# Expert tiles issued between the attention rounds, from a routing table that grows by chunks, and gates summed in two parts

### Which function is being tuned?

```python
x = _layernorm(x + _L0_attn_ref(x, ...), axis=-1)                  # state scan along the 64 tokens
x = _layernorm(x + _L0_xattn_ref(x, ctx_1024, ctx_1024, ...), axis=-1)
x = _layernorm(x + _L0_ffn_ref(x, ...), axis=-1)

# in the attention
log_fg = jax.nn.log_sigmoid(fg)
cs = jnp.cumsum(log_fg, axis=2)
log_D = where(ltr, cs - cs.T, -inf) + ig.T
max_log_D = jnp.max(log_D, axis=-1, keepdims=True)
D = jnp.exp(log_D - max_log_D)
C = (qh @ kh.T / sqrt(DH)) * D
normalizer = jnp.maximum(jnp.abs(jnp.sum(C, axis=-1)), jnp.exp(-max_log_D))
h = C / (normalizer + EPS) @ vh

# in the experts
logits = jnp.einsum('btd,de->bte', x, gate_w)
probs = jax.nn.softmax(logits, axis=-1)
expert_weights, expert_indices = jax.lax.top_k(probs, TOP_K)
for i in range(E):
    wi = jnp.where(expert_indices == i, expert_weights, 0.0).sum(-1)
    h = silu(x @ w1[i]) * (x @ w3[i])
    out = out + (h @ w2[i]) * wi[..., None]
```

### What was edited?

The 72 expert tiles are no longer one loop behind the attention. After each routed chunk VectorE extends the table: 1 slot after the first chunk, 8 after each of the next six, and the remaining 23 after the last; only rows in full tiles are handed out before the last chunk. Tiles 0 to 4 stand in the attention round numbered 3, and eight tiles in each of the rounds 4 to 8, placed between the steps of the round on every engine; tiles 45 to 71 follow the last round. Loops are written out, and the tiles use fewer PSUM banks (the product with w1, the product with w3, the transposed hidden rows and a bank shared by the transposed input and the output have one bank each). ScalarE now copies the transposed input, and it changes its function table by hand inside the rounds. The gates are summed in two parts, chunks 0 to 4 inside the last scan chunk and chunks 5 to 7 during rounds 1 to 3. Constants are made on GpSimd during the scan. The rounds read the first layer's output, and its transpose, in place instead of through copies, and the result of the attention is written in place.

```diff
-        NTAB = NTIL + 1
-        SPARE = NTAB - K2 * T // P
+        SPARE = NTIL + 1 - K2 * T // P
+        EARLY = (NCH - 2) * E + 1
+        LATE = NTIL - EARLY
...
+        def batch_of(i):
+
+            return NCH - 1 if i >= EARLY else (i + E - 1) // E
+
+        def first_tiles(c):
+
+            return range(E * (c - 3) - 3, E * (c - 3) + 1) if c >= 4 else range(0)
+
+        def second_tiles(c):
+
+            if c == 3:
+                return range(0, 5)
+            return range(E * (c - 2) - 7, E * (c - 2) - 3) if c >= 4 else range(0)
+
+        LAST_TILES = range(E * (NCH - 2) - 3, NTIL)
 
...
-            def load_x1(c, again=True):
-                if again:
-                    sp.wait_ge(z2_done, c)
...
+                                 c_blocks[:, c, b].rearrange("p (h e) -> p h e", h=H)).then_inc(values_loaded, 16)
+
...
+            def load_x(i):
+                b = batch_of(i)
+                sp.wait_ge(tab_done, b + 1)
+                row = sp.value_load(rowt[0:1, i:i + 1], min_val=0, max_val=E * REG + (SPARE - 1) * P)
+                sp.wait_ge(rows_sent[b % 2], 128 * (b // 2 + 1))
+                if b == NCH - 1:
+                    sp.wait_ge(zero_out, 16 * (E + 1))
+                if i >= 4:
+                    sp.wait_ge(xT_tr, i - 3)
                 close_wait(sp)
-                sp.dma_start(x2_all[:, ds(c * CH, CH)].rearrange("p (b d) -> p b d", b=TB),
-                             x2_st[:]).then_inc(x2_kept, 16)
-
-            load_m(0, again=False)
-            load_T(0, again=False)
-            load_v(0, again=False)
-            load_x1(0, again=False)
+                sp.dma_start(xin[:, i % 4], xg_dram[ds(row, P), 0:D]).then_inc(x_in[i % 4], 16)
+
...
+            for c in range(-1, NCH + 1):
+                if c == 3:
+                    for i in range(4):
+                        load_x(i)
+                ahead_of(first_tiles(c))
+                if c + 2 < NCH:
+                    load_heads(c + 2)
+                if c != 2 and c + 3 < NCH:
+                    load_m(c + 3)
+                ahead_of(second_tiles(c))
+                if c + 2 < NCH:
+                    load_v(c + 2)
+                if c == 2:
+                    store_m(1)
+                    load_m(c + 3)
...
+            def sum_gates(part):
+                lo, hi = (v * TB * H for v in GATED[part])
+                pe.wait_ge(lfg_done, part + 1)
+                pe.wait_ge(const_step, 7)
+                nc.tensor.matmul(pq[:, 0:hi - lo], tri[:], lfg[:, lo:hi], start=True, stop=True).then_inc(cs_made, 1)
+
+            def turn_g(part):
+                pe.wait_ge(g_made, part + 1)
+                nc.tensor.transpose(pq[:, 0:P], g_sb[:], ident[:]).then_inc(gT_made, 1)
+
+            def turn_m(part):
+                pe.wait_ge(m_ready, part + 1)
+                if part == 0:
+                    pe.wait_ge(h_done, STEPS * NCH)
+                nc.tensor.transpose((pq[:] if part else pa[:, 1])[:, 0:P], mrow[:, part], ident[:]).then_inc(mT_made, 1)
+
...
+            def up(i, stage):
+                pe.wait_ge(tab_done, batch_of(i) + 1)
+                eo = pe.value_load(eoff[0:1, i:i + 1], **offsets)
+                if stage == 0:
+                    pe.wait_ge(ffn_loaded, 32 * E + 16)
+                    pe.wait_ge(xT_cp, i + 1)
+                    if i:
+                        pe.wait_ge(sil_done, i)
+                    close_wait(pe)
+                    nc.tensor.matmul(pB[:, 0], xgT[:, i % 4], w1_flat[:, ds(eo, F)], start=True, stop=True).then_inc(up1_done, 1)
+                else:
+                    if i:
+                        pe.wait_ge(mul_done, i)
+                    close_wait(pe)
+                    nc.tensor.matmul(pB[:, 1], xgT[:, i % 4], w3_flat[:, ds(eo, F)], start=True, stop=True).then_inc(up3_done, 1)
+
+            def turn_h(i):
+                pe.wait_ge(mul_done, i + 1)
+                if i:
+                    pe.wait_ge(hT_cp, i)
+                for f in range(FB):
+                    last = nc.tensor.transpose(py[:, f * P:(f + 1) * P], hs[:, i % 2, f * P:(f + 1) * P], ident[:])
+                last.then_inc(hT_tr, 1)
+
+            def down(i):
+                eo = pe.value_load(eoff[0:1, i:i + 1], **offsets)
+                pe.wait_ge(hT_cp, i + 1)
+                pe.wait_ge(xT_cp, min(i + 5, NTIL))
+                if i:
+                    pe.wait_ge(y_cp, i)
+                close_wait(pe)
+                for f in range(FB):
+                    last = nc.tensor.matmul(pq[:, P:P + D], hT[:, i % 2, f * P:(f + 1) * P], w2_flat[:, ds(eo + f * D, D)],
+                                            start=(f == 0), stop=(f == FB - 1))
+                last.then_inc(dn_done, 1)
+
+            def expert_tile(i):
+                up(i, 0)
+                if i + 2 < NTIL:
+                    turn_x(i + 2)
+                up(i, 1)
+                if i >= 1:
+                    turn_h(i - 1)
+                if i >= 2:
+                    down(i - 2)
+
+            def expert_tiles(tiles):
+                for i in tiles:
+                    expert_tile(i)
+
...
+            for c in range(0, NCH + 1):
+                front, back = c + 1 < NCH, c >= 1
+                first, second = first_tiles(c), second_tiles(c)
+                if front:
+                    scores(c + 1, 0)
+                if c == 0:
+                    turn_x1(NCH - 1)
+                if c == 2:
+                    turn_g(1)
                 if back:
                     turn_x2(c - 1)
+                expert_tiles(first[0:1])
                 if front:
-                    scores(c + 1, range(0, 1))
+                    scores(c + 1, 1)
                 if back:
                     logits(c - 1)
+                expert_tiles(first[1:3])
                 if front:
-                    scores(c + 1, range(1, 2))
-                    scores(c + 1, range(2, H))
+                    scores(c + 1, 2)
+                expert_tiles(first[3:])
+                if front:
+                    scores(c + 1, 3)
                     weighted_values(c + 1, 0)
+                if c == 3:
+                    turn_x(0)
+                    turn_x(1)
+                expert_tiles(second[0:1])
+                if front:
                     weighted_values(c + 1, 1)
+                expert_tiles(second[1:3])
                 if back:
                     ranks(c - 1)
-
-            attend_round(-1, back=False)
-            attend_round(0, back=False)
...
+                expert_tiles(second[3:])
+                if c == 0:
+                    gate_products(NCH - 1)
+                if c == 1:
+                    sum_gates(1)
+                if c == 2:
+                    turn_m(1)
+            expert_tiles(LAST_TILES)
+            turn_h(NTIL - 1)
+            down(NTIL - 2)
+            down(NTIL - 1)
...
+            def log_exp_table():
+
+                nc.scalar.preload_act_table_set("natural_log_exp_and_others")
+
...
+            for c in range(0, NCH + 1):
+                front, mid, back = c + 1 < NCH, c < NCH, c >= 1
+                first, second = first_tiles(c), second_tiles(c)
+                if c == 1:
+                    fold_gates(1)
                 if back:
-                    act.wait_ge(x2T_done, c + ONE)
-                    nc.scalar.copy(x2T_st, pq[:]).then_inc(x2T_copied, 1)
+                    copy_x2T(c - 1)
+                expert_tiles(first[0:1])
+                if mid:
+                    square_heads(c)
+                expert_tiles(first[1:2])
+                if mid and c >= 4:
...
+            def table(c):
+
+                last = c == NCH - 1
+                n = LATE if last else E if c else 1
+                at = EARLY if last else E * c - E + 1 if c else 0
+                slots = slice(at, at + n)
+                shape = [P, n, E]
+                if c == 0:
+                    dve.wait_ge(const_step, CONSTS)
+                dve.wait_ge(ranks_read, c + 1)
+                tlink(nc.vector.tensor_tensor(cnt[:], carry[:], regbase[:] if last else region[:], ALU.subtract))
+                tlink(nc.vector.tensor_tensor(kcmp, cnt[:].unsqueeze(2).to_broadcast([P, E, T // P]), kstep[:],
+                                              ALU.is_gt if last else ALU.is_ge))
+                tlink(nc.vector.tensor_reduce(ntl[:], kcmp, AX.X, ALU.add))
+                tlink(nc.vector.scalar_tensor_tensor(ready[:], ntl[:], float(P), given[:, 0:E], ALU.mult, ALU.subtract))
+                tlink(nc.vector.tensor_tensor_scan(cum[:], onesf[:], ready[:], 0.0, ALU.mult, ALU.add))
+                tlink(nc.vector.tensor_tensor(ahead[:], given[:, 1:E + 1], given[:, 0:E], ALU.subtract))
+                tlink(nc.vector.scalar_tensor_tensor(skip[:], ahead[:], float(REG), ready[:], ALU.add, ALU.subtract))
+                tlink(nc.vector.tensor_tensor(tge[:, 0:n], tix[:, 0:n].unsqueeze(2).to_broadcast(shape),
```

(167 more changed lines are left out.)

806 lines of the change are left out of this document (351 added, 455 removed).

### Where does the old version spend its time?

The page is one execution under the profiler, slowest core; times in us unless marked ns, Lnnn a source line. Parts: engine busy times, 40 slices in busy tenths (PEclk is TensorE's granted clock), DMA queues, the critical chain, the costliest instruction groups (busy, mean ns, idle before and its releaser), DMA issues.

```text
span 791.3 us, 13018 instructions
## 1 busy us (share of the span) xinstructions
PE 564.0 (71%) x3154; PEld 350.4 (44%) x3155; DVE 443.6 (56%) x915; ACT 316.7 (40%) x633; POOL 375.9 (48%) x321
## 2 busy tenths in 40 slices
PE   3488798898887862565556621499999999999910
PEld 1133353453443452564445511156666666566610
DVE  1799989999998512786565675122222222222235
ACT  2456556565573321122121221044444444344427
POOL 2498787797697533224455347022222222222242
PEclk9999999999998955555555555599999999999965
DMA  4354654544636106653334244111111111111175
GB/s 147 134 188 139 195 177 142 190 168 158 209 133 213 54 13 126 134 124 95 91 108 116 67 160 112 33 29 37 40 40 40 40 40 37 37 40 40 38 185 144
DMA packets 99182, 83.36 MB, mean 105 GB/s; under 512 B 51712, under 2 KB 80128, under 8 KB 99024
## 3 DMA queue, kind: packets, MB, share of 16 engines
q1 hardware_dynamic: 87392, 65.30, 28.8%
q10 hardware_dynamic: 7248, 8.39, 3.6%
q0 software_dynamic: 4512, 9.32, 3.5%
HBM read 63.82 MB, written 12.86 MB: 97 GB/s over the span
## 4 chain that ended last, share of the span: by engine, by line
PE 35%; issue 22%; DVE 18%; POOL 9%; DMA 5%; another core or an unknown queue 4%; ACT 3%; SPq 2%; DVEq 1%; ACTq 0%; POOLq 0%
PE pa L986 8%; PE pB L987 7%; DVE h L1316 5%; POOL hc L627 4%; PE py L1005 4%; PE pC L1005 4%; PE pC L994 4%; DVE u L1307 3%; PE py L784 3%; DMA y_dram<-zrow 2%; ACT w_flat L1269 1%; PE pq L1013 1%; DVE y_sb L1475 1%; DMA w_flat<-y_dram 1%
## 5 line engine op out<-in xcount | busy, mean ns | idle before, releaser
L627 POOL TENSOR_TENSOR hc<-h,Crep 128x1024 f32<-128x1024 f32 x64 | 150.0, 2356 | 22.5 <-DVE h L1316 19.6
L733 POOL DMA_INDIRECT y_dram<-x_all,meta x72 | 69.1, 960 | 192.2 <-ACT x_all L1238 187.2
L784 PE MATMUL py<-hc,ident 128*128 128x512 f32 x256 | 122.6, 607 | 6.3 <-POOL hc L627 6.3
L1654 DVE COPY x_all<-pq 128x128 f32<-128x128 f32 x72 | 21.0, 291 | 166.5 <-PE pq L1013 107.4
L1224 ACT ACTIVATE u<-pa 128x512 f32<-128x512 f32 x72 | 43.0, 597 | 124.3 <-PE pB L987 87.5
L715 POOL DMA_INDIRECT xg_dram<-x2r,idx x56 | 55.3, 988 | 77.0 <-DVE idx L1557 62.1
L986 PE MATMUL pa<-w_flat,x_all 128*128 x144 | 79.3, 633 | 7.2 <-issue 4.4
L1307 DVE TENSOR_TENSOR u<-dx,pC 128x1024 f32<-128x1024 f32 x64 | 76.8, 1200 | 13.2 <-PE pC L773 13.2
L1316 DVE TENSOR_TENSOR_SCAN h<-pa,u 128x1024 f32<-128x1024 f32 x32 | 73.0, 2281 | 8.4 <-ACT pa L1087 8.4
L987 PE MATMUL pB<-w_flat,x_all 128*128 x144 | 74.9, 602 | 0.0
L784 PEld LDWEIGHTS py<-hc,ident 128*128 128x128 f32 x256 | 48.9, 195 | 57.9 <-issue 39.8
(11 more groups left out here) (221 smaller groups left out, 955.3 us busy)
## 6 DMA issues: line engine op xcount, KB each, us to landing
Crep<-c_dram SPq DMA_DIRECT2D x64, 512.0 KB, 3.9
x_all<-xg_dram SPq DMA_DIRECT2D x73, 64.0 KB, 1.8
w_flat<-in_w ACTq DMA_DIRECT2D x16, 256.0 KB
hc<-m_dram SPq DMA_DIRECT2D x16, 256.0 KB
xbuf<-in_x_tok SPq DMA_DIRECT2D x8, 256.0 KB, 5.5
cT_st<-in_ctx_T SPq DMA_DIRECT2D x8, 256.0 KB, 5.0
dx<-x1T_all SPq DMA_DIRECT2D x8, 256.0 KB, 2.5
dx<-in_ctx_T SPq DMA_DIRECT2D x8, 256.0 KB, 3.2
```

Of the source, the lines that this page charges most:

```text
L627: nc.gpsimd.tensor_tensor(hc[:, K % 4], h[:, K % 3], Crep[:, K % 4].rearrange("p a t -> p (a t)"), ALU.mult).then_inc(hc_done, 1)
L733: nc.gpsimd.indirect_dma_start(out=y2_dram, out_offset=bass.IndirectOffsetOnAxis(ap=meta[:, slot % 4, 0:1].bitcast(i32), axis=0), in_=yt[: ...
L784: last = nc.tensor.matmul(py[:], ident[:], hc[:, K % 4, i * CH:(i + 1) * CH], start=False, stop=(K % STEPS == STEPS - 1 and i == 1))
```

### What were the times without the change?

| | before |
|---|---|
| time, median of 3 runs | 792.78 us (791.76 to 793.89) |
| profiled execution: its own time, span | 793.05 us, 791.3 us |
| TensorE busy | 564.0 us (71%) |
| VectorE busy | 443.6 us (56%) |
| GpSimd busy | 375.9 us (48%) |
| ScalarE busy | 316.7 us (40%) |
| mean granted TensorE clock, share of full | 0.823 |

### What happened to the run time?

New time over old: 1.0261, so slower.

The changed kernel takes 812.06 us (median of 10 runs, 807.46 to 816.45) against 792.11 us of the kernel before on the same chips: a ratio of 1.0261, with a 95% interval of 1.0228 to 1.0293. It is slower, and lies outside the forecast range.

The account below looks back on a forecast made before the run. TensorE was taken to bound the tile stage, waits between engines the attention rounds. 793 us, less 25 (start), less 165 (tiles leaving), plus 110 (longer rounds), plus 7 (clock drops), gave 720 us, range 690 to 765 us.

Parts of the forecast that it names:

- A tile of 3.3 us, eight of them 26 us of TensorE, so a mixed round of 40 us: Rounds with eight tiles: 26 us of tiles beside 6.4 us of attention on TensorE, 40 us a round against 22 us.
- Waits of the rounds that the tiles would fill: Attention rounds: bound by waits between engines, no engine busy over 13.34 of 22 us; in the half-clock case tiles fill some 30 us.
- The start 25 us earlier: Between scan and first mask: with gate block, constants and priming scatters inside the scan, the first round starts about 25 us earlier.
- A table step of 5 us paid in each round: End of each round on VectorE: a table step takes about 5 us, of which the copies that leave give some back.
- The gap before the first tile and the tiles behind the rounds: Behind the rounds: 45 of 72 tiles leave, the 32 us hole shrinks to some 15 us; about 165 us gone, 145 us net.
- the strongest way to the other side: Mixed rounds: TensorE stays at half clock, 45 tiles cost about 3.2 us more each, about 830 us; chance of slower overall 0.07.

### Why was the prediction wrong?

The forecast was 720 us: 793 us, less 25 us for an earlier start, less 165 us for 45 tiles that leave the stretch behind the rounds, plus 110 us for longer rounds, plus 7 us for the clock. The kernel took 812.06 us.

**The main cause of the measured outcome is one shared PSUM bank.** To fit the tiles beside the attention, the change lets the product down of tile i-2 and the transposed input of tile i+2 share a bank, and the product down therefore waits until ScalarE has copied that input away. With only this undone, the kernel took 774.1 us instead of 812.06 us, 0.9788 of the kernel before (0.9742 to 0.9834): 38 us, more than the 20 us by which the change lost. TensorE's idle time in front of the product down, in the four rounds 4 to 7, fell from 23.8 to 0.4 us. With all tiles put behind the rounds, where nothing else is in their way, the same edit took a tile from 3.91 to 3.55 us and the kernel from 825.63 to 798.36 us. Undoing the bank alone turns the loss into a gain; it is 38 us of the 92 us by which the forecast missed, and the rest is accounted for below as far as the runs go.

How the wait works is seen in one mixed round of the changed kernel, a round that holds eight tiles beside the attention (timeline: start, us, engine, instruction, idle before and what ended it):

```profile
475.16 0.60 PE L1037 MATMUL py<-ident,u 128*128 128x128 f32 x4
...
478.20 0.60 ACT L1321 ACTIVATE u<-pB 128x512 f32<-128x512 f32 x1 [5.25 <-remote]
478.70 0.26 ACT L1327 COPY Crep<-pq 128x128 f32<-128x128 f32 x1
...
479.19 2.07 PE L1048 MATMUL pq<-hc,Crep 128*128 x8 [3.44 <-issue]
```

The product down (L1048) has its operands from an earlier tile. It starts 0.23 us after ScalarE's copy out of pq (L1327) has ended, and that copy stands behind the silu (L1321) in ScalarE's order. So what delays ScalarE here stops TensorE: ScalarE was idle for 5.25 us before the silu, for a signal that came late (last section). The eight pieces then took 2.07 us at a granted clock of 0.50, about twice the 1.06 us that they took at 466.41 us, where it was 1.00.

The two uses touch different columns of the bank, over all 128 partitions, and the kernel still waits for the whole bank. No run here tried the columns without the wait, so whether it is needed is not shown.

Point by point:

- **A tile of 3.3 us, eight of them 26 us of TensorE, so a mixed round of 40 us** (the step that failed). I took the tile's price from the old loop, though the diff shows that its two banks for each product became one and that the transposed input moved in with the output. The tile measured 3.91 us behind the rounds. The forecast let a round grow by 18 us for 26 us of tiles; in rounds 4 to 7, 32 tiles lengthened the rounds by 120.9 us, 3.78 us each, so next to nothing of them was hidden. The first three of these rounds took 51 to 54 us, with TensorE busy for 41 to 45 us where 26 + 6.4 us were forecast. With the bank undone they took 44 to 48 us, and a tile added 3.0 us; a part of the excess remains.
- **Waits of the rounds that the tiles would fill**: only with independent work. The tile steps stand in the same in-order lists as the round's, and with the shared bank TensorE's product down hung on ScalarE's list.
- **ScalarE's function tables** were not in my sum at all. There are four loads of 1.28 us in each of the rounds 4 to 7. Without the silu and the loads the kernel took 786.62 us, 25.4 us less; with the bank undone first, the loads were worth only 7.6 us. Most of their cost came through the bank. The 16 loads in these rounds took 1283 ns each, and the trace shows hardly any time beside them: a load from 481.69 us to 482.97 us begins 0.02 us after the activation before it, and the next activation starts 0.01 us after the load.
- **The start 25 us earlier**: the first mask of the attention came 28 us earlier, but the first chunk's result only 8.4 us. With the load of w2 and the store of zero rows moved off the head of SyncE's queue, the kernel took 802.09 us, 10 us less, and that result came 7.5 us earlier still. The other 9 us were not traced; the scan's tail, which now stands between the first chunk's steps, is where I would look, and no run tried it.
- **A table step of 5 us paid in each round**: it took 3.9 us, and is mostly not paid. With no tiles in the rounds they took 22.3 us with the table against 22.0 us before; with thirteen of its steps doubled the changed kernel grew by 6 us for 24.5 us of work (8.5 us by the ratios to the kernel before).
- **The gap before the first tile and the tiles behind the rounds**: forecast at 145 us less, measured 115.6 us less; the dearer tile costs 27 x 0.65 us, 18 us, of the missing 29 us. With the bank undone this stretch is still 17 us above its forecast.
- **The clock**: the strongest way to the other side was half clock in the mixed rounds, at about 830 us. The time came near that, but not in that way: the granted clock was 0.84 to 0.96 in these rounds. In the round at 0.84 it was 0.50 from 457.8 to 461.2 us, from 471.5 to 474.8 us, from 478.3 to 485.1 us and from 488.6 to 491.9 us, about a third of the 52.8 us, and 1.00 in the windows between and behind these. Two of these dips stand at the stops of the timelines: TensorE was idle for 2.56 us up to 470.63 us, and from 471 to 474 us the granted clock was 0.58; it was idle for 3.44 us up to 479.19 us, and from 479 to 482 us the clock was 0.50. But it was also idle for 1.63 us up to 508.84 us, and no dip followed: from 492.0 to 522.6 us the clock was 1.00. That the dips are in part a cost of the waits is my estimate from these times; no run tried it alone. With the bank undone TensorE was busy for 149.7 us in rounds 4 to 7 instead of 161.2 us, for as many instructions, at a granted clock of 0.92 instead of 0.88: 11.6 of the 24.2 us that these rounds gained.

The rest stays open. With the bank undone the start lies 16 us above its forecast, of which 7 to 10 us are the queue order, rounds 4 to 7 lie 25 us above theirs, and the tiles behind the rounds 17 us. Why the tile still takes 3.55 us, and not 3.26 us as before, is not known; that its two products up now have separate waits and register loads is a rival that no run tested with the bank undone.

### What carries over to other kernels?

When a diff makes two stages share a PSUM bank, look for the waits that come with it, and ask whose program order now holds TensorE; a bank that was shared with a copy of another engine tied the two engines together here (23.8 us of idle time of TensorE in four rounds, 0.4 us with a bank of its own). Price interleaved work by the shape that it has after the change, not by the loop it came from, and take off a hidden share only for what does not hang on the same engine's list. A transfer whose issue is long (here a store of 6.79 us; moving it and the load of w2 gave 10.0 us) goes behind the loads that the next stage waits for.

### What was not expected of the hardware?

In the mixed rounds, results of TensorE reached the other engines late. GpSimd issues eight scatters of routed rows just before. In the changed kernel:

```profile
470.63 1.09 PE L985 MATMUL pC<-rw,Crep 128*128 128x8 f32 x8 [2.56 <-DVE Crep L1599]
...
473.99 0.96 POOL L739 DMA_INDIRECT xg_dram<-x2r_last,idx_last  x1 [0.30 <-issue]
...
478.16 0.19 DVE L1656 COPY lgc<-pC 128x32 f32<-128x32 f32 x1 [5.87 <-remote]
```

The logits' products are recorded as ended at 471.72 us (the profile models the ends of products), and nothing else is waited for by VectorE's copy, which had been free for 5.87 us when it began at 478.16 us; ScalarE's silu, released by TensorE as well, began at 478.20 us. The last of the eight scatters ended at 474.95 us. In the five rounds with eight tiles this copy began 1.5 to 6.4 us after the products' recorded end. In four rounds of the kernel before, which hold no tiles, it began 3.2 to 3.3 us after it, and VectorE likewise waited 4.77 us for scores, up to 407.43 us.

The scatters alone do not do it. With all tiles behind the rounds, the same copy in rounds 4 to 7 began 0.04 us after the products, with the scatters still running:

```profile
424.81 1.85 PE L983 MATMUL pC<-rw,Crep 128*128 128x8 f32 x8 [6.30 <-DVE Crep L1597]
...
426.70 0.19 DVE L1654 COPY lgc<-pC 128x32 f32<-128x32 f32 x1 [0.70 <-issue]
...
427.13 0.96 POOL L737 DMA_INDIRECT xg_dram<-x2r_last,idx_last  x1 [0.30 <-issue]
```

What holds the signals stays open. With the product down in a bank of its own, the copy is still 5.6 to 6.6 us late in each round with eight tiles, and the kernel is 38 us faster all the same: TensorE hardly stands still before the product down any more (0.4 us in rounds 4 to 7).
